# Softmax denominators, one weight's absolute sums and the row transposes moved off VectorE and TensorE, in a transformer layer with binarized weights

## The edit

Denominators: each step's exponentials go in as two halves of 256 queries, each to its own strip of 32 partitions, so psD holds full sums in 128 x 256 and needs no addition. ScalarE takes the log straight from psD, into a buffer of its own, and the exponential of its negative; four DMAs of 64 partitions spread that to the 128 x 512 layout of the numerators. The buffer takes the place of one buffer for exponentials (8 become 7). Sums of |w1|: w1 is loaded a second time with its output rows on the partitions, and VectorE sums the magnitudes along each row in one instruction per 128 rows; the products with ones (A) are gone. Row transposes: one DMA transpose per tile of 128 rows, issued by SyncE; the T units and their moves out of psF are gone. The planner's constants are set anew.

```diff
-NPT = 8
+NPT = 7
...
-EARLY = 354.0
-VS = 8
+D_LN = 1
+B_SCORE, B_STAY, B_MANY, B_ONE, B_FILL = 235.0, 69.0, 341.0, -231.0, 87.0
+QD = 33
+SLACK = {"B": 991, "N": 1480}
+V0 = 3
+VS = 7
...
-            old = [("w1_sign", i - 2), ("w1_abs", i - 2)] if i >= 2 else []
+            old = [("w1_sign", i - 2)] if i >= 2 else []
             job("SP", "w1_load", (i,), [("scores", 16 + 8 * i)] + old, 3, 560, 512 << 10)
             job("ACT", "w1_sign", (i,), [("w1_load", i)], 3)
-            job("DVE", "w1_abs", (i,), [("w1_load", i),
-                                        ("a_evict", ("A", i // 8 - 1)) if i and i % 8 == 0 else None], 4,
-                2900 if i % 8 else 1450)
-            if i % 8 == 7:
-                self.short.append(("A", i // 8))
+            job("SP", "w1_rows", (i,), [("scores", 16 + 12 * i), ("a1_row", i - 2) if i >= 2 else None], 3, 560,
+                512 << 10)
+            job("DVE", "a1_row", (i,), [("w1_rows", i)], 4)
+        job("DVE", "a1_mean", (), [("a1_row", NFC - 1)], 4)
...
-            self.job("DVE", "dsum", (g,), [("grouped", g)] + old, 0)
-            self.job("ACT", "den", (g,), [("dsum", g)], 2)
-            self.job("POOL", "att", (g,), [("num", g), ("den", g), ("att_store", g - 2) if g >= 2 else None], 1)
+            self.job("ACT", "den_ln", (g,), [("grouped", g), ("den_spread", g - 2) if g >= 2 else None], D_LN)
+            self.job("ACT", "den_inv", (g,), [("den_ln", g)], 2)
+            self.job("SP", "den_spread", (g,), [("den_inv", g)] + old, 0, 2200, 131072)
+            self.job("POOL", "att", (g,), [("num", g), ("den_spread", g), ("att_store", g - 2) if g >= 2 else None], 1)
...
+                job("SP", "t_load", (m,), [("ln_out", m), ("rope", ("K", NP2 - 1, NBLK - 1)) if m >= 4 else None,
+                                           ("f1", m // 4 - 2, NFC - 1) if m >= 8 else None], 1, 560, 160000)
...
+    w1f = [area(65536 + 4096 * i, 4096, F32) for i in range(2)]
+    deni = [area(96256 + 1024 * i, 1024, F32) for i in range(2)]
...
+            elif what == "w1_rows":
+                i = ev[1]
+                if i >= 2:
+                    e.wait_ge(SEM["a1_row"], i - 1)
+                e.dma_start(out=w1f[i % 2], in_=w1r[i]).then_inc(SEM["w1_rows%d" % (i % 2)], 16)
+            elif what == "den_spread":
+                g = ev[1]
+                e.wait_ge(SEM["den_inv"], g + 1)
+                if g >= 2:
+                    e.wait_ge(SEM["att"], g - 1)
+                for ch in range(2):
+                    for ph in range(2):
+                        e.dma_start(out=denb[g % 2][64 * ph:64 * ph + 64, 256 * ch:256 * ch + 256],
+                                    in_=deni[g % 2][64 * ch:64 * ch + 64, :]).then_inc(
+                            SEM["den_r%d" % (g % 2)], 16)
...
+            elif what == "t_load":
+                m = ev[1]
+                e.wait_ge(SEM["x2_bf"], m + 1)
+                if m >= 8 and m % 4 == 0:
+                    e.wait_ge(SEM["f1"], (m // 4 - 1) * NFC)
+                elif m == 4:
+                    e.wait_ge(SEM["rope"], 2 * NG)
+                c = (m % 4) * 1024
+                e.dma_start_transpose(out=x2f[m // 4 % 2][:, c:c + 1024].rearrange("p (d q) -> p d q", q=128),
+                                      in_=x2bf[m % 2]).then_inc(SEM["t_ld%d" % (m % 2)], 16)
...
-                    e.wait_ge(SEM["fill_done"], units[("T", m - 2, 1)] + 1)
+                    e.wait_ge(SEM["t_ld%d" % (m % 2)], 16 * (m // 2))
...
-                elif kind == "A":
-                    if i == 0:
-                        e.wait_ge(SEM["w1_acc"], 8 * (u[1] + 1))
-                    mm = e.matmul(ps[:, i:i + 1], wacc[:, i * 128:(i + 1) * 128], onec,
-                                  start=True, stop=True)
...
-                else:
-                    m, hf = u[1], u[2]
-                    if i == 0:
-                        e.wait_ge(SEM["x2_bf"], m + 1)
-                    c = (hf * 4 + i) * 128
-                    mm = e.matmul(ps[:, i * 128:(i + 1) * 128], x2bf[m % 2][:, c:c + 128], ident,
-                                  start=True, stop=True)
...
-                    e.wait_ge(SEM["den_ev"], 3 * g)
+                    e.wait_ge(SEM["den_ln"], g)
                 for n in (n0, n0 + 1):
                     k = STEPS[n][2]
                     c0 = max(0, k - 4 * Ts) * 128
-                    for eh in range(2):
-                        q = eh if Ts == 0 else 2 * (n % 2) + eh
-                        mm = e.matmul(psD[32 * q:32 * q + 32, c0:512], onesb[:, 0:32],
-                                      pt[n % NPT][:, eh * 512 + c0:(eh + 1) * 512],
-                                      start=(k == 0 or Ts > 0 and k == 1),
-                                      stop=(k == 4 * Ts + 3 or Ts > 0 and k == 4 * Ts + 2))
+                    for q in range(4):
+                        eh, lo, hi = q % 2, max(c0, 256 * (q // 2)), 256 * (q // 2) + 256
+                        if lo < hi:
+                            mm = e.matmul(psD[32 * q:32 * q + 32, lo - 256 * (q // 2):256], onesb[:, 0:32],
+                                          pt[n % NPT][:, eh * 512 + lo:eh * 512 + hi],
+                                          start=(k == 0), stop=(k == 4 * Ts + (1, 3)[q // 2]))
...
-                    e.wait_ge(SEM["t_ev"], 8 * u + 8)
+                    e.wait_ge(SEM["t_ld0"], 16 * (2 * u + 2))
+                    e.wait_ge(SEM["t_ld1"], 16 * (2 * u + 2))
...
-            elif what == "den":
+            elif what == "den_ln":
                 g = ev[1]
-                e.wait_ge(SEM["den_ev"], 3 * g + 3)
-                den = denb[g % 2]
-                e.activation(den, den, AF.Ln, scale=2.0 ** 40, bias=tiny).then_inc(SEM["den_ln"], 1)
+                e.wait_ge(SEM["pv"], last_step(g // NBLK, g % NBLK) + 1)
+                if g >= 2:
+                    e.wait_ge(SEM["den_r%d" % (g % 2)], 64 * (g // 2))
+                e.activation(deni[g % 2], psD[:, 0:256], AF.Ln, scale=2.0 ** 40, bias=tiny).then_inc(
+                    SEM["den_ln"], 1)
+            elif what == "den_inv":
+                g = ev[1]
                 e.wait_ge(SEM["den_ln"], g + 1)
-                e.activation(den, den, AF.Exp, scale=-1.0).then_inc(SEM["den_inv"], 1)
+                e.activation(deni[g % 2], deni[g % 2], AF.Exp, scale=-1.0).then_inc(SEM["den_inv"], 1)
...
-            elif what == "dsum":
-                g = ev[1]
-                den, first = denb[g % 2], g % NBLK == 0
-                e.wait_ge(SEM["pv"], last_step(g // NBLK, g % NBLK) + 1)
-                if g >= 2:
-                    e.wait_ge(SEM["att"], g - 1)
-                e.tensor_copy(den[0:64, :], psD[0:64, :]).then_inc(SEM["den_ev"], 1)
-                if first:
-                    e.tensor_copy(den[64:128, :], psD[0:64, :]).then_inc(SEM["den_ev"], 2)
-                else:
-                    e.wait_ge(SEM["den_ev"], 3 * g + 1)
-                    e.tensor_tensor(den[64:128, :], den[0:64, :], psD[64:128, :], ALU.add).then_inc(
-                        SEM["den_ev"], 1)
-                    e.tensor_tensor(den[0:64, :], den[0:64, :], psD[64:128, :], ALU.add).then_inc(
-                        SEM["den_ev"], 1)
-            elif what == "w1_abs":
+            elif what == "a1_row":
                 i = ev[1]
-                e.wait_ge(SEM["w1_ld%d" % (i % 2)], 16 * (i // 2 + 1))
-                if i % 8 == 0:
-                    if i:
-                        e.wait_ge(SEM["a1_ev"], i // 8)
-                    e.scalar_tensor_tensor(wacc, wf[i % 2], -1.0, wf[i % 2], ALU.mult,
-                                           ALU.max).then_inc(SEM["w1_acc"], 1)
-                else:
-                    e.wait_ge(SEM["w1_acc"], i)
-                    e.scalar_tensor_tensor(wacc, wf[i % 2], 0.0, wacc, ALU.min,
-                                           ALU.subtract).then_inc(SEM["w1_neg"], 1)
-                    e.wait_ge(SEM["w1_neg"], i - i // 8)
-                    e.scalar_tensor_tensor(wacc, wf[i % 2], 0.0, wacc, ALU.max,
-                                           ALU.subtract).then_inc(SEM["w1_acc"], 1)
+                e.wait_ge(SEM["w1_rows%d" % (i % 2)], 16 * (i // 2 + 1))
+                e.tensor_reduce(a1[:, i:i + 1], w1f[i % 2], AX.X, ALU.add, apply_absolute_value=True).then_inc(
+                    SEM["a1_row"], 1)
+            elif what == "a1_mean":
+                e.wait_ge(SEM["a1_row"], NFC)
+                e.tensor_scalar_mul(a1, a1, 1.0 / D).then_inc(SEM["a1_ev"], 1)
...
-            elif what == "t_evict":
-                u = ev[1]
-                m, hf = u[1], u[2]
-                e.wait_ge(SEM["fill_done"], units[u] + 1)
-                if hf == 0 and m >= 8 and m % 4 == 0:
-                    e.wait_ge(SEM["f1"], (m // 4 - 1) * NFC)
-                elif u == ("T", 4, 0):
-                    e.wait_ge(SEM["rope"], 2 * NG)
-                c = (m % 4) * 1024 + hf * 512
```

(42 more changed lines are left out.)

30 lines of the change are left out of this document (8 added, 22 removed).

## The computation

```python
# x: [16, 2048, 1024], 16 heads of 64, causal; w1: [4096, 1024], w2: [1024, 4096]
Q, K, V = split_heads(x @ Wq.T), split_heads(x @ Wk.T), split_heads(x @ Wv.T)
Q, K = rope(Q), rope(K)
probs = softmax(where(causal, Q @ K.T * scale, -inf))
x = layernorm(x + merge_heads(probs @ V) @ Wo.T)
def binarize(w):                      # alpha: one number for each output row
    return mean(abs(w), axis=1, keepdims=True) * sign(w)
h = gelu(x @ binarize(w1).T + b1)
x = layernorm(x + h @ binarize(w2).T + b2)
```

## Where the time went without the edit

| | before |
|---|---|
| median of 3 runs (lowest to highest) | 1974.97 us (1974.31 to 1975.73) |
| the profiled execution, its span on the slowest core | 1973.36 us, 1971.8 us |
| TensorE, VectorE, ScalarE, GpSimd busy | 1818.0, 1024.8, 925.4, 414.3 us |
| 400 to 600 us (attention): TensorE, VectorE, ScalarE busy of 200 us | 178.65, 157.10, 156.66 |
| 1200 to 1400 us (feed-forward): the same | 199.47, 65.02, 41.19 |
| DMA share in these two stretches | 0.51, 0.24 |
| granted TensorE clock in these two stretches | 0.96, 1.00 |
| VectorE busy on the sums of psD (four lines) | 43.0 + 11.0 + 33.2 + 33.1 us |
| VectorE busy on the magnitudes of w1 (three lines) | 4.9 + 39.6 + 34.1 us |
| first and last start of a transpose matmul | 929.7, 1785.8 us |

### Profiler output for the unedited kernel

The page is one execution under the profiler, slowest core; times in us unless marked ns, Lnnn a source line. Parts: engine busy times, 40 slices in busy tenths (PEclk is TensorE's granted clock), DMA queues, the critical chain, the costliest instruction groups (busy, mean ns, idle before and its releaser), DMA issues.

```text
span 1971.8 us, 39224 instructions; the slowest of 8 cores (1950.5 to 1971.8 us)
## 1 busy us (share of the span) xinstructions
PE 1818.0 (92%) x12643; PEld 802.3 (41%) x12804; DVE 1024.8 (52%) x1810; ACT 925.4 (47%) x1090; POOL 414.3 (21%) x472
## 2 busy tenths in 40 slices
PE   4888988898988997888899999999999999999998
PEld 1333333343433333333344444444444444444443
DVE  2678877877778895897422314223133232331203
ACT  0478867887878895988530220311303113022130
POOL 1122112222333343433321201202112021120000
PEclk9999989999999998999999999999999999999999
DMA  8242324255442336324421212212122021210101
GB/s 142 72 106 69 95 73 103 78 118 123 112 109 64 95 108 171 103 76 152 135 97 65 86 43 97 96 51 89 54 86 98 32 107 43 86 54 33 65 1 65
DMA packets 86580, 169.97 MB, mean 86 GB/s; under 512 B 14320, under 2 KB 55664, under 8 KB 84720
## 3 DMA queue, kind: packets, MB, share of 16 engines
q1 hardware_dynamic: 79904, 144.37, 22.3%
q0 software_dynamic: 6480, 23.07, 7.6%
HBM read 127.54 MB, written 46.14 MB: 88 GB/s over the span
## 4 chain that ended last, share of the span: by engine, by line
PE 73%; issue 8%; ACT 6%; DVE 6%; DMA 5%; SPq 1%; POOL 0%; DVEq 0%; another core or an unknown queue 0%; ACTq 0%; POOLq 0%
PE psS L1066 23%; PE psP L1091 20%; PE psF L951 6%; PE psF L989 5%; ACT AR L1113 5%; PE psS L1014 5%; PE psP L1039 4%; PE psF L959 4%; DMA AR<-AR 3%; PE psF L1091 3%; PE psP L1049 2%; SPq L755 1%; DMA AR<-w1p 1%; DVE AR L1253 1%; DVE AR L1246 1%
## 5 line engine op out<-in xcount | busy, mean ns | idle before, releaser
L1113 ACT ACTIVATE AR<-psS,cols 128x1024 bf16<-128x1024 f32 (+3 forms) x640 | 592.7, 982 | 148.2 <-PE psS L1014 93.7
L1147 ACT ACTIVATE AR<-psS,b1s,a 128x512 bf16<-128x512 f32 x256 | 198.9, 777 | 738.5 <-PE psS L1066 738.5
L1066 PE MATMUL psS<-AR 128*128 128x512 bf16 x2048 | 460.4, 380 | 4.1 <-DVE AR L1335 4.1
L1091 PE MATMUL psP<-AR 128*128 128x512 fp8e4 x1792 | 391.3, 379 | 0.0
L1066 PEld LDWEIGHTS psS<-AR 128*128 128x128 fp8e4 x2048 | 198.4, 98 | 234.3 <-issue 7.0
L951 PE MATMUL psF<-AR 128*128 128x512 bf16 x941 | 242.9, 388 | 46.1 <-DMA AR<-wkp 18.4
L1014 PE MATMUL psS<-AR 64*128 64x512 bf16 (+3 forms) x1280 | 208.2, 357 | 59.0 <-ACT AR L1113 53.0
L1091 PEld LDWEIGHTS psP<-AR 128*128 128x128 bf16 x1792 | 174.5, 98 | 212.0 <-issue 5.1
L1343 DVE TENSOR_TENSOR AR<-psP,AR 128x1024 f32<-128x1024 f32 x28 | 34.3, 1225 | 366.5 <-PE psP L1091 366.5
L1039 PE MATMUL psP<-AR 128*32 128x512 bf16 (+3 forms) x2560 | 189.6, 360 | 1.5 <-issue 0.8
L951 PEld LDWEIGHTS psF<-AR 128*128 128x128 bf16 x1024 | 87.8, 99 | 161.6 <-issue 84.7
(11 more groups left out here) (77 smaller groups left out, 1734.9 us busy)
## 6 DMA issues: line engine op xcount, KB each, us to landing
AR<-AR SPq DMA_DIRECT2D x512, 32.0 KB, 2.2
AR<-w1p SPq DMA_DIRECT2D x32, 512.0 KB, 4.2
AR<-w2p SPq DMA_DIRECT2D x32, 512.0 KB, 3.9
AR<-xs SPq DMA_DIRECT2D x32, 512.0 KB, 3.8
x_d<-AR SPq DMA_DIRECT2D x32, 512.0 KB, 2.6
AR<-x_d SPq DMA_DIRECT2D x32, 512.0 KB, 3.4
y<-AR SPq DMA_DIRECT2D x32, 512.0 KB, 2.7
AR<-xp POOLq DMA_DIRECT2D x8, 1024.0 KB, 14.7
```

What stands on the lines that cost most here:

```text
L1066: mm = e.matmul(psS[:, (fc % 4) * 512:(fc % 4 + 1) * 512], bw1[:, dc, fc * 128:(fc + 1) * 128], src[:, :, dc, :], start=(dc == 0), stop=(d ...
L1091: mm = e.matmul(ps[:, hf * 512:(hf + 1) * 512], h_fm[c][:, j * 128:(j + 1) * 128], bw2[c // 8][:, c % 8, hf * 512:(hf + 1) * 512], start=( ...
L1113: e.activation(pt[n % NPT].rearrange("p (e q) -> p e q", q=512)[:, :, c0:512], psS[:, o:o + 1024].rearrange("p (e q) -> p e q", q=512)[:, ...
L1147: e.activation(h_fm[fc], psS[:, (fc % 4) * 512:(fc % 4 + 1) * 512], AF.Gelu, bias=b1s[:, fc:fc + 1], scale=a1[:, fc:fc + 1]).then_inc(SEM[ ...
```

## Expected

TensorE was taken to bound both stages (busy 99.7% in feed-forward, about 89% in attention). Terms 14.1 + 13.2 + 8.4 = 35.7 us at most; 11 whole plus two thirds of 25 gave 27 us off, 1948 us, range 1931 to 1967.

## Measured

Change in run time: -1.7%.

| | before | after |
|---|---|---|
| median of 4 runs each (lowest to highest) | 1974.64 us (1973.15 to 1975.73) | 1941.10 us (1939.81 to 1943.72) |
| ratio, 95% interval | | 0.9825 [0.9812, 0.9838] |
| profiled execution, its span on the slowest core | 1973.36, 1971.8 us | 1939.81, 1937.9 us |
| first matmul of f1 starts (attention is over) | 965.3 us | 942.2 us |
| from there to the end | 1006.5 us | 995.7 us |

The change took off 33.5 us, 1.75%. Of the 33.9 us between the two spans, 23.1 lie ahead of the first f1 and 10.8 behind it.

A forecast was written before the change was run, and what follows sets the result against it.

The forecast's parts named there:

- The transposes in feed-forward: Feed-forward, TensorE: units of 0.22 us leave, 10 to 11 of 14.1 us there; the DMA transposes' latency should be hidden.
- The denominators' matmuls: Attention, TensorE: twice as many matmuls of half the columns; columns, not the count of instructions, set their time.
- The waits on psD: Attention: TensorE's 8.4 us of waits for VectorE's sum go; the spread transfers delay only GpSimd's product.
- The rival: Attention: log in ScalarE's queue, one buffer fewer, 0.6 us lost per group, 38 us more, near 1986 us; slower 0.08.
- The second load of w1: Attention: 16 MB more on DMA under half busy; sums' 9.0 us and 4.2 us of waits leave TensorE.
- Attention's sum: Attention: of the other 25 us of TensorE's freed time and waits, two thirds come back, 16 us.

## Review

### Why the prediction was right in its time and off in its reasons

- Forecast 1948 us in 1931 to 1967, measured 1941.1 us: 33.5 us off where 27 were forecast.
- **The transposes in feed-forward: right.** The step said that a unit of four small matmuls holds TensorE 0.22 us, that 10 to 11 us of this lie in feed-forward, where TensorE hardly waits, and that the DMA's latency is hidden. 56 of the 64 units lie there, which is 12.3 us and not 10 to 11. With the transposes alone moved to DMA, the part of the run from the first f1 on fell from 1006.5 to 994.9 us; in the full change it fell to 995.7. One transpose landed 3.7 us after its issue (median). TensorE waited 3.3 us for them, once, ahead of the first f1, where it had waited 4.1 us for VectorE.
- **The denominators' matmuls: right.** Twice as many of half the width, busy 128.3 us after 128.8 before.
- **The waits on psD: over-sized.** The step said that the 8.4 us of TensorE's waits for VectorE's sum go, and that the transfers which spread the reciprocals delay only GpSimd's product. GpSimd's product then delayed VectorE's move of the numerators by 12.4 us (0.4 before), and that move held TensorE 3.3 us (0.4 before). TensorE's waits for both sums fell by 5.0 us, from 10.4 to 5.4. With the denominators alone changed they did not fall at all.
- **The rival: it did not come.** The log in ScalarE's queue ended 0.7 us of TensorE's waits; the waits of the scores for exponentials fell from 53.0 to 39.3 us.
- **The second load of w1: right in its effect.** The step called the DMA under half busy in that stage; its share was 0.42 over attention, though 0.51 from 400 to 600 us, and rose to 0.57. With w1's sums alone changed the share was 0.48, and the kernel 28 us faster.
- **Attention's sum: the step that failed.** It added up TensorE's freed time and waits only, and took two thirds of them: 16 us. It named VectorE's loss of 2 us per group and gave it no term, nor the planner's new constants. Measured: 23.1 us, near the whole of that sum. The size alone would not refute the sum; the single parts speak against it, each with the error of a new order: with w1's sums alone changed attention gave 26.9 us where TensorE's freed time and waits were 13.9, and with the denominators alone 21.6 us where no product of TensorE was freed and its waits for the sums stayed.
- **That the total came within 7 us is in part luck.** The new constants, which have no term, made the changed kernel 11 us faster (1951.9 to 1941.1 us), and the unchanged one 21 us slower (1971.7 to 1992.8 us).
- **The main cause of the outcome.** Of the 33.5 us about 11 are the row transposes gone from TensorE in feed-forward. The other 23 lie in attention. They need the relief of VectorE, whose busy time there fell from 732.9 to 584.7 us: with that load put back as reductions that nobody reads, everything else as changed, the time went from 1941 to 2053 us in the same order, and to 1982.6 us (ratio to before 1.0055 [1.0030, 1.0080]) in an order planned for it. At the new constants attention took 990.6 us with the old work, 984.2 us with the new work and VectorE's load put back, and 942.2 us as changed, so that load makes 42.0 of 48.4 us there. So the gain of attention does not stand without the relief.
- **How far that goes.** That the relief is worth the whole 23 us is not shown, for two reasons. 17.6 of the 42.0 us are one wait ahead of the first f1, and the constants were chosen for the light load. And beside the kernel before, whose order was tuned for the heavy load, TensorE's idle time fell by only 4.3 us of 20.9 (mean of the six cores with complete records), while its busy time fell by 16.6, of which about 11 are products that are gone: those of w1's sums, 9.7 us, and an eighth of the transposes.
- **Why VectorE counts while it is only 76% busy in attention.** All that TensorE puts into the two banks of psF in attention leaves through VectorE, in one queue. When that queue is late, the next projection waits for its bank (with the load back in the same order, Q and K's idle time rose from 49.7 to 88.0 us and V's from 15.6 to 33.8 us). The granted clock fell as the gaps grew: it was 0.94 of full speed over attention, after 0.98, and in one stretch of 20 us with TensorE busy 10.4 us it was 0.87, in another with 19.3 us busy it was 1.00. Such a mean lies between the two levels, 1.2 and 2.4 GHz. The same matmuls were busy 28.6 us longer. The Trainium skill, "TensorE: Matmul & The Clock Gate", section "What's actually happening", describes a gate that gives 1.2 GHz to an engine that idles and 2.4 GHz to one that is busy. The trace agrees in its direction, by the two stretches.
- **Why the parts do not add up.** The order is part of the result. With the old constants the three parts together had gained 10 us in attention, where two of them alone had 27 and 22. For w1's sums, putting back VectorE's load or TensorE's load each cost 17 us of the 27; an order alone moves attention by as much (25 us on the kernel before), so these runs do not divide the gain. What stays open is how the 23 us split between TensorE's freed products, VectorE's relief and its fit with the order, as no kernel with VectorE's load put back was given constants of its own. Also untried are one buffer for exponentials fewer by itself, and what the new queue of small transfers costs. VectorE waits 93.0 us for swapped rows where it waited 32.1, but 45.7 us with the same transfers and order and its load put back.

### What to carry to other kernels

An engine below 80% that empties the buffers of the bottleneck is a term of the sum, not slack: ask what each microsecond of it holds up, and price it by putting unread work on it, in an order tuned for that work. Where TensorE was 99% busy, work taken off it came back almost in full (11.6 of 12.3 us). A wait that is taken off one buffer can come in ahead of the next: add up the waits on both. In a kernel whose order is tuned, an experiment with one part has an error of the order's size (here some 20 us of 1975): keep the order fixed, or run the order's change alone beside it.

### What was not expected of the hardware

- Unread work on VectorE in an order that did not plan for it cost 0.70 us of the stage per us of work (115.2 for 163.6), and 0.38 us (17.1 for 45) with a smaller load, with no consumer of the added results.
- The same matmuls of attention (8822 and 8823 records) were busy 796.1 us at a mean granted clock of 0.98 and 824.7 us at 0.94: a quarter of that slowdown was longer busy time and not waiting.
- A DMA transpose of 128 x 1024 in bf16, SBUF to SBUF, landed in 3.7 us (median) and held the issuing queue 1.5 us; at the longest it took 10.2 us to land and held the queue 3.7 us. f1's first wait for one was 3.3 us in the kernel after and 20.9 us where the last tiles came late.
- Eight ones-products of 256 columns in four strips of 32 partitions cost TensorE no more than four of 512: over the run, 2304 narrow ones were busy 128.3 us and 1280 wide ones 128.8 us.
